# Two token halves for the last group's second FFN layer and what follows it, with new instruction orders on four engines

## What was changed

For the last group alone, `hidden` of layer 1, `gelu`, `hid_low`, `down`, `ffn_out`, `ffn_moments`, the root and `result` take a half `h` of 256 tokens; the other groups pass `None` and keep their full width. The turns of the two banks, formerly arithmetic, are now a list. On all four compute engines calls trade places. `keep_busy(2)` adds two matmuls ahead of the first transpose; on ScalarE the softplus of group 3 stands ahead of the first `silu`, and the table load that it had to itself is left out. The diff, cut to its core:

```diff
+        def half_cols(h):
+            return slice(0, GW) if h is None else slice(h * GW // 2, (h + 1) * GW // 2)
+        def tiles(h):
+            return range(GT) if h is None else range(h * GT // 2, (h + 1) * GT // 2)
+        turns = []
+        for b in range(B):
+            last = (b + 1) * BG - 1
+            for layer in range(2):
+                for g in range(b * BG, last + 1):
+                    halves = (0, 1) if layer == 1 and g == G - 1 else (None,)
+                    for h in halves:
+                        for m in range(M):
+                            if layer == 1 and g == last and m == 2:
+                                turns.append(("down", last, 0) if h == 1 else ("down", last - 1, None))
+                            turns.append(("hidden", layer, g, m, h))
+            turns.append(("down", last, 1 if last == G - 1 else None))
...
# hidden: the same eight matmuls, on half_cols(h) of the bank and of the source
+                        mm = product(ps_two[:, turn % 2, half_cols(h)], c, w_his[:, scaled(c):scaled(c) + P],
+                                     src_hi[:, g % BG, k, half_cols(h)], src_lo[:, g % BG, k, half_cols(h)], k == 0,
+                                     k == M - 1, general)
...
# TensorE, the end
-                hidden(1, 3, general, [0])
-                hidden(1, 3, general, [1])
+                hidden(1, 3, general, [0], 0)
+                hidden(1, 3, general, [1], 0)
                 down(2, general)
-                hidden(1, 3, general, [2])
-                hidden(1, 3, general, [3])
-                down(3, general)
+                hidden(1, 3, general, [2], 0)
+                hidden(1, 3, general, [3], 0)
+                hidden(1, 3, general, [0], 1)
+                hidden(1, 3, general, [1], 1)
+                down(3, general, 0)
+                hidden(1, 3, general, [2], 1)
+                hidden(1, 3, general, [3], 1)
+                down(3, general, 1)
...
# VectorE, the end
             ffn_out(2)
             ffn_moments(2)
-            hid_low(1, 3, [2])
+            hid_low(1, 3, [2], 0)
+            hid_low(1, 3, [3], 0)
             result(2)
-            hid_low(1, 3, [3])
-            ffn_out(3)
-            ffn_moments(3)
-            result(3)
+            hid_low(1, 3, [0], 1)
+            ffn_out(3, 0)
+            ffn_moments(3, 0)
+            hid_low(1, 3, [1], 1)
+            hid_low(1, 3, [2], 1)
+            hid_low(1, 3, [3], 1)
+            ffn_out(3, 1)
+            ffn_moments(3, 1)
+            result(3, 0)
+            result(3, 1)
...
# VectorE, the middle (after the change)
             residual(2)
             moments2(2)
+            hid_low(0, 0, [3])
+            hid_low(0, 1, [0])
+            residual(3)
+            moments2(3)
             hid_low(0, 1, [1])
+            hid_low(0, 1, [2])
+            hid_low(0, 1, [3])
             weights_low(3)
-            hid_low(0, 1, [2])
-            residual(3)
             weights_low(4)
-            hid_low(0, 1, [3])
-            moments2(3)
+            weights_low(5)
+            a_low(2)
             hid_low(1, 0, [0])
...
# TensorE, the middle
                 hidden(1, 0, general, [2])
+                a_transpose(2)
                 hidden(1, 0, general, [3])
                 hidden(1, 1, general, [0])
-                a_transpose(2)
                 hidden(1, 1, general, [1])
+                a_transpose(3)
                 up(2, general, [0])
                 up(2, general, [1])
-                a_transpose(3)
                 down(0, general)
...
# ScalarE, before the first silu: weights_scaled(1), weights_scaled(2) and weights_high(2) leave
# the relu_sums and come after silu(0, [1]), up_hi(0, 1) and up_hi(0, 3)
             relu_sums(1, [7])
+            softplus_ln(2)
+            z_positive(2)
+            z_size(3)
             a_high(0)
-            softplus_ln(2)
+            softplus_exp(3)
+            z_positive(3)
+            softplus_ln(3)
             nc.scalar.preload_act_table_set("silu_and_others")
             silu(0, [0])
...
-            nc.scalar.preload_act_table_set("natural_log_exp_and_others")
-            softplus_exp(3)
-            softplus_ln(3)
             nc.scalar.preload_act_table_set("gelu_and_others")
...
# TensorE, ahead of the FFN
+            attn_counter(1)
+            counter(3)
+            a_transpose(0)
+            attn_data(2)
             with pe.If(flag_value() == 0):
```

More of the change, by code:

```diff
@@ L222, in scaled, with hid_index, down_turn @@
             return c - 2 * HID
[L226 to L243, removed]
+        def half_cols(h):
[14 more added lines that the diff above has]
+            turns.append(("down", last, 1 if last == G - 1 else None))
+        hids = [turn[1:] for turn in turns if turn[0] == "hidden"]
+        downs = [turn[1:] for turn in turns if turn[0] == "down"]
+        def hid_index(layer, g, m, h=None):
+            return hids.index((layer, g, m, h))
+        def down_turn(g, h=None):
+            return turns.index(("down", g, h))
         def turn_read(turn):
[L247 to L250, removed]
+            kind, *what = turns[turn]
+            if kind == "down":
+                return down_read, downs.index(tuple(what)) + 1
+            return gelu_done, hids.index(tuple(what)) + 1
         def gate_tile(n):
@@ L372, in _ @@
             row_length(1)
+            softplus_hi(0)
+            rstd_pow(1, 0)
+            softplus_hi(1)
+            rstd_pow(2, 0)
+            rstd_pow(1, 1)
+            row_length(2)
+            softplus_hi(2)
+            rstd_pow(2, 1)
+            row_length(3)
             weights_high(0)
-            softplus_hi(0)
             weights_high(1)
             weights_high(2)
[L377 to L385, removed]
             softplus_hi(3)
             rstd_pow(1, 2)
+            weights_high(3)
+            weights_high(4)
             rstd_pow(1, 3)
@@ L394, in _ @@
             rstd_pow(3, 0)
+            norm3(0)
             rstd_pow(3, 1)
-            norm3(0)
             result(0)
@@ L407, in root, with last_root @@
                 nc.scalar.activation(root0[:, g], base0[:, g], ACT.Sqrt).then_inc(root_ready, 1)
-            def last_root():
-                act.wait_ge(base_ready[3], G)
-                nc.scalar.activation(root3[:], base[:, 2, G - 1], ACT.Sqrt).then_inc(root3_ready, 1)
+            def last_root(h):
+                act.wait_ge(base_ready[3], G + h)
+                t = slice(tiles(h)[0], tiles(h)[-1] + 1)
+                nc.scalar.activation(root3[:, t], base[:, 2, G - 1, t], ACT.Sqrt).then_inc(root3_ready, 1)
             def n_high(g):
@@ L492, in up_hi, with gelu @@
                                      scale=1.0 / LO_SCALE).then_inc(up_hi_ready, 1)
-            def gelu(layer, g, ms=range(M)):
+            def gelu(layer, g, ms=range(M), h=None):
                 dst = (he_hi, ho_hi)[layer]
@@ L498, in gelu @@
                 for m in ms:
-                    n = hid_index(layer, g, m)
-                    src = ps_two[:, hid_turn(n) % 2]
+                    n = hid_index(layer, g, m, h)
+                    src = ps_two[:, turns.index(("hidden", layer, g, m, h)) % 2, half_cols(h)]
                     act.wait_ge(hid_ready, n + 1)
-                    nc.scalar.activation(dst[:, g % BG, m], src, ACT.Gelu,
+                    nc.scalar.activation(dst[:, g % BG, m, half_cols(h)], src, ACT.Gelu,
                                          scale=scale[:, m:m + 1]).then_inc(hid_hi_ready, 1)
@@ L517, in _ @@
             root(2)
+            attn_weights_high()
+            relu_sums(0, [2])
             root(3)
-            relu_sums(0, [2])
-            attn_weights_high()
             relu_sums(0, [3])
-            weights_scaled(1)
+            weights_high(1)
             relu_sums(0, [4])
@@ L526, in _ @@
             n_high(2)
+            z_positive(0)
+            relu_sums(0, [6])
             n_high(3)
+            relu_sums(0, [7])
             nc.scalar.preload_act_table_set("natural_log_exp_and_others")
             softplus_exp(0)
-            relu_sums(0, [6])
-            z_positive(0)
-            relu_sums(0, [7])
             softplus_ln(0)
@@ L535, in _ @@
             z_size(1)
+            relu_sums(1, [1])
             softplus_exp(1)
+            relu_sums(1, [2])
+            softplus_ln(1)
+            relu_sums(1, [3])
             z_positive(1)
[L538 to L543, removed]
             relu_sums(1, [4])
-            weights_high(2)
             relu_sums(1, [5])
             z_size(2)
+            softplus_exp(2)
             relu_sums(1, [6])
-            softplus_exp(2)
             relu_sums(1, [7])
+            softplus_ln(2)
+            z_positive(2)
+            z_size(3)
             a_high(0)
-            softplus_ln(2)
+            softplus_exp(3)
+            z_positive(3)
+            softplus_ln(3)
             nc.scalar.preload_act_table_set("silu_and_others")
             silu(0, [0])
```

(205 more changed lines are left out.)

32 lines of the change are left out of this document (12 added, 20 removed).

## What the kernel has to compute

```python
# attention part
normed = data * rsqrt(max(sum(data * data), 1e-12))
sim = einsum('bnd,bmd->bnm', normed, normed)
counter = softplus(sum(relu(sim), -1) @ W1 + b1)
attn = concatenate([data, counter], -1) @ W2
# FFN part: ternary weights, one scale per output feature
h = silu((x @ w1.T) * s1) * ((x @ w2.T) * s2)        # 128 -> 512
h = gelu((h @ h1.T) * t1)                             # 512 -> 512
h = gelu((h @ h2.T) * t2)                             # 512 -> 512
ffn = (h @ w3.T) * s3                                 # 512 -> 128
# block
x = x + layernorm(attn(layernorm(x)))
x = x + layernorm(ffn(layernorm(x)))
```

## Baseline

| | before |
|---|---|
| time, median of 3 | 141.22 us (141.17 to 141.34) |
| profiled execution: time / span | 141.28 / 139.4 us |
| TensorE busy | 119.5 us (86%) |
| VectorE busy | 110.4 us (79%) |
| ScalarE busy | 107.4 us (77%) |
| GpSimd busy | 46.8 us (34%) |
| chain that ended last | PE 34%, DVE 32%, ACT 17%, issue 7%, POOL 5%, DMA 2% |

### Profiler output for the unedited kernel

The page is one execution under the profiler, slowest core; times in us unless marked ns, Lnnn a source line. Parts: engine busy times, 40 slices in busy tenths (PEclk is TensorE's granted clock), DMA queues, the critical chain, the costliest instruction groups (busy, mean ns, idle before and its releaser), DMA issues.

```text
span 139.4 us, 2320 instructions
## 1 busy us (share of the span) xinstructions
PE 119.5 (86%) x722; PEld 60.6 (43%) x722; DVE 110.4 (79%) x348; ACT 107.4 (77%) x173; POOL 46.8 (34%) x72
## 2 busy tenths in 40 slices
PE   6858999889956989899999994999989999999600
PEld 2333376545524523544444443645533444464500
DVE  0989999477998889999999995698518877459790
ACT  3137999999997999997777698499999777773700
POOL 2000591097173002300337996000000034997100
PEclk9999999999999999999999999999999999999975
DMA  4999200000000000000000000000000000012202
GB/s 154 291 289 392 83 0 5 0 0 2 0 0 0 5 0 0 0 2 5 0 0 2 0 0 0 5 0 0 0 0 9 0 0 0 0 75 76 79 5 80
DMA packets 3758, 5.43 MB, mean 39 GB/s; under 512 B 416, under 2 KB 1824, under 8 KB 3744
## 3 DMA queue, kind: packets, MB, share of 16 engines
q1 hardware_dynamic: 3744, 5.25, 11.3%
HBM read 4.20 MB, written 1.05 MB: 38 GB/s over the span
## 4 chain that ended last, share of the span: by engine, by line
PE 34%; DVE 32%; ACT 17%; issue 7%; POOL 5%; DMA 2%; DVEq 0%
PE ps_two L727 9%; PE ps_two L730 9%; DVE stats L937 6%; ACT silu_f L482 4%; ACT relu_sink L425 4%; DVE he_lo L1038 4%; DVE x L1019 3%; PE ps_up L659 3%; DVE w_lo L1112 3%; PE ps_up L661 2%; PE ps_up L660 2%; POOL nrm L326 2%; DVE ho_lo L1061 2%; DVE mv L940 2%; DMA x<-data 2%
## 5 line engine op out<-in xcount | busy, mean ns | idle before, releaser
L317 POOL TENSOR_TENSOR rstd<-base,neg_half 128x4 f32<-128x4 f32 x11 | 14.1, 1280 | 48.6 <-DVE base L946 48.5
L727 PE MATMUL ps_two<-ho_hi,w_hi 128*128 128x512 f16 x64 | 24.2, 379 | 1.3 <-ACT gelu_f L506 1.2
L727 PE MATMUL ps_two<-he_hi,w_hi 128*128 128x512 f16 x64 | 24.3, 379 | 0.1
L730 PE MATMUL ps_two<-he_lo,w_his 128*128 128x512 f16 x64 | 24.3, 379 | 0.0
L730 PE MATMUL ps_two<-ho_lo,w_his 128*128 128x512 f16 x64 | 24.2, 379 | 0.0
L506 ACT ACTIVATE gelu_f<-ps_two,colk 128x512 f32<-128x512 f32 x32 | 21.9, 684 | 0.5 <-DVE sink L1038 0.5
L425 ACT ACTIVATE relu_sink<-ps_up 128x1024 f32<-128x1024 f32 x16 | 16.4, 1024 | 1.2 <-PE ps_up L661 1.1
L502 ACT ACTIVATE ho_hi<-ps_two,colk 128x512 f16<-128x512 f32 x16 | 11.0, 687 | 7.3 <-PE ps_two L730 7.3
L1038 DVE CUSTOM_DVE_ANT_0 ho_lo<-gelu_f,ho_hi 128x512 f16<-128x512 f32 x16 | 11.3, 717 | 5.2 <-ACT gelu_f L506 5.2
L502 ACT ACTIVATE he_hi<-ps_two,colk 128x512 f16<-128x512 f32 x16 | 11.0, 688 | 4.2 <-PE ps_two L730 4.1
L1061 DVE SCALAR_TENSOR_TENSOR ho_lo<-ho_hi,gate_f 128x512 f16<-128x512 f16 x16 | 10.9, 709 | 4.1 <-ACT ho_hi L491 4.1
(11 more groups left out here) (124 smaller groups left out, 260.7 us busy)
## 6 DMA issues: line engine op xcount, KB each, us to landing
wf<-h_w SPq DMA_DIRECT2D x2, 1024.0 KB, 9.1
x<-data SPq DMA_DIRECT2D x4, 256.0 KB, 3.2
wf<-up_w SPq DMA_DIRECT2D x1, 512.0 KB, 5.4
out<-x SPq DMA_DIRECT2D x2, 256.0 KB, 2.5
out<-x SPq DMA_DIRECT2D x4, 128.0 KB, 2.3
wf<-w_w SPq DMA_DIRECT2D x1, 256.0 KB, 10.4
aw<-attn_w SPq DMA_DIRECT2D x1, 128.0 KB, 3.7
ident<-identity SPq DMA_DIRECT2D x1, 64.0 KB, 3.1
```

The lines of the kernel that those rows point to most:

```text
L317: nc.gpsimd.tensor_tensor(rstd[:, n - 1, g], base[:, n - 1, g], neg_half[:, 0:GT], ALU.pow).then_inc(rstd_ready[n], 1)
L727: nc.tensor.matmul(dst, w_hi[:, w], hi, start=first, stop=False)
L730: return nc.tensor.matmul(dst, w_for_lo, lo, start=False, stop=last)
```

## Forecast, written ahead of the run

The prediction took ScalarE to set the pace up to about 60 us, then TensorE, then a serial chain at the end. It summed 1.2 + 1.2 + 1.0 = 3.4 us, from 141.2 to 137.8 us, between 135.6 and 140.7.

## Measured

The kernel now needs 1.4% more time.

| | before | after |
|---|---|---|
| time, median of 10 | 141.29 us | 144.0 us |
| ratio, 95% interval | | 1.0143 (1.0092 to 1.0195) |
| profiled execution: time / span | 141.28 / 139.4 us | 144.92 / 143.1 us |
| busy: TensorE / VectorE / ScalarE / GpSimd | 119.5 / 110.4 / 107.4 / 46.8 us | 123.1 / 112.5 / 108.7 / 51.2 us |

The change makes the kernel slower.

The account below looks back on a forecast made before the run.

Parts of the forecast that it names:

- End: Final serial chain through ScalarE, VectorE and TensorE: half-width steps save 2.1 us, less 0.9 and 0.2 us; net 1.0 us won.
- Middle: From 60 us on: GpSimd finishes group 3's normalisation early enough that 1.2 us of TensorE's 1.8 us gap goes.
- Front: Up to about 60 us, where ScalarE is full: one table load of 1.28 us goes, winning about 1.2 us.
- The rival named in the forecast: Front: first silu and hidden layer some 3 us later, 84 us gap stays, about 143 us; slower had chance 0.13.

## Afterwards

### Why the prediction was wrong

The forecast was 137.8 us, 3.4 below before. The changed kernel takes 1.0143 times the time before, 2.0 us more. The cause is in two parts of like size. The halves, run alone on the old orders, cost 0.71% (1.0 us; interval 0.35 to 1.07%), as 1.5 us of waits for a free bank at the half-width blocks eat what their shorter steps save. The new orders, run alone with the old end, cost 0.54% (0.8 us; 0.02 to 1.06%), mainly because the transpose of group 3 waits for a GpSimd normalisation that the new place made slower.

**End: forecast 1.0 us won, measured 1.0 lost.** The forecast set 2.1 us saved by half-width steps against 0.9 for the first half's last product and 0.2 for a second reciprocal. The savings behind the last hidden block were sized well. From ScalarE's read of it to the scaling of the product 0.92 us were saved (2.79 to 1.87) and from there to the last result 0.78 (3.93 to 3.15), 1.7 together where the forecast had 2.1 less 0.2. The extra 0.9 us of the first half's last product was counted too. The step that failed is the silent one, that half-width hidden blocks keep TensorE as full as full-width ones. A full block is 1.73 us of TensorE and 1.27 of ScalarE. A half block is 0.87 us of TensorE, but two passes of ScalarE still take 0.84, since a pass shrinks only from 0.69 to 0.47. With two banks in turns, TensorE must then wait for ScalarE's read at nearly every half block, and these came 0.98 to 1.07 us apart. With the halves alone the stretch from the last full block to the last block grew by 2.5 us, 1.5 of them these gaps and 0.9 the product: against the 1.7 saved, 0.8 lost in the trace, for 1.0 in the measured times. With the halves alone and four banks in turns the half blocks came 0.87 us apart and the stretch shrank by 1.47 us. Yet the trace kept only 0.34 us of that, as the last product then waited 1.3 us for VectorE's list; the measured times, 1.0014 of the kernel before with an interval from 0.9953 to 1.0076, against 1.0071 with two banks, can't tell that from no gain.

**Middle: forecast 1.2 us won, measured a loss.** The forecast was that group 3's residual and moments, moved ahead on VectorE, would let GpSimd finish early enough for most of TensorE's 1.8 us gap to go. The mechanism began so: GpSimd's normalisation of group 3 started at 77.99 instead of 82.65 us. But its four tiles took 7.2 us instead of 3.1, so they ended only 0.5 us sooner. The step that failed is "early enough": it holds only if the tiles take at the new place what they took at the old one. There three weight low parts and six hidden low parts now run on VectorE almost without a gap. Without the three weight low parts the tiles took 1.74 us and the kernel 1.0019 times the time before, with 2.9 us less work on VectorE; with these calls moved to a place after the tiles 1.73 us, and 1.0079 times, since the gates then waited for them. The Trainium skill's "SBUF — State Buffer", section "Who interferes with whom", says that a VectorE instruction with two SBUF inputs contends with a GpSimd instruction that reads SBUF. The trace agrees: the tile beside the weight low parts took 2.88 us, the one beside an operation with one input in PSUM 0.45.

What made this delay dear is the second edit of the same region: the transpose that waits for the tiles had moved ahead of two up blocks that need nothing from it. The forecast counted on most of the wait being gone and gave this move no price. TensorE idled 2.4 us with 1.7 us of ready work behind it in its list, and in the profiled run the clock then stood at its half level for about 3.4 us. With this one call put back, and all else as changed, the kernel took 1.0035 times the time before (0.9995 to 1.0075): about 1.5 of the 2.0 us, some 0.6 to 2.4 by the intervals. No other single move tested brought as much. It can exceed the net loss of the orders, because other moves win something: in that run the second block of group 3's first hidden layer was read at 109.72 us, for 110.33 before.

**Front: forecast 1.2 us won, measured none.** The forecast was that ScalarE, being full there, gains the 1.28 us of a table load that goes. The load did go, and ScalarE's busy time from 40 to 50 us fell from 9.22 to 8.19 us. But at 66 us the changed kernel was 0.17 us late. The step that failed is that time freed on ScalarE is time won. VectorE was at 8.71 of 10 us there before and at 9.56 after, and the first gate came at 46.72 for 45.65 us although the first silu came 0.18 us sooner: residual, moments and a scaling of other groups now stand ahead of it in VectorE's list. ScalarE then waited 0.42 us for that gate and 1.04 us for a transpose that had itself waited 0.65 us for VectorE's normalisation. A rival stands beside this: three weight conversions of 1.05 us each (at 46.02, 51.75 and 55.10) were moved in between the first silu and the first gelu, and the forecast gave them no price ("only moved"). No run here isolated this part, so how the loss divides stays open.

The rival named in the forecast, a first silu 3 us later, didn't happen; its remark that the gap near 84 us could stay did.

### What to carry to other kernels

A duration read from a trace holds for what ran beside it: GpSimd's tile is 0.45 us or 2.9 depending on VectorE's list, so a plan that starts such work earlier must look at what VectorE does at the new time. In an in-order list, put the call with the uncertain wait behind work that is ready; here one transpose in the wrong place cost about 1.5 of the 2.0 us. When a unit is halved, compare the fixed parts of its consumer with the halved producer, and count the buffers between them: here two banks kept full blocks at 1.73 us, their time on TensorE, but half ones came 0.98 to 1.07 us apart for 0.87.

### What the runs showed of the hardware that was not expected

GpSimd was held across several VectorE instructions in a row, not only for one: a tile that took 0.45 us elsewhere took 2.88 us, from just after the start of three weight low parts (77.77) to just after their end (80.72). VectorE seems to lose too: a hidden low part that takes 0.69 us took 1.09 at 65.17 us, beside a GpSimd weight conversion at 64.90 that took 0.83 us, for 0.61 before the change.

After the 2.4 us gap TensorE's granted clock was 0.50, the 1.2 GHz level, from 86 to 88 us and back at 1.00 from 89. In the run with the transpose put back, with a gap of 0.6 us, it stayed at 1.00. Before the change a gap of 1.8 us at the same place had left it at 1.00. In the run with the orders alone the gap was 2.4 us again and the clock fell again. Shorter gaps were followed by either level: the 1.2 us wait ahead of the first up block, at 44 us, was followed by 0.50 for about 4 us in the trace of the four-bank kernel and by 1.00 in the traces of the kernel before and of the halves alone, where the code up to there is the same. That the gap caused the drop was not tested by itself. In the two traces the first block of group 3's first hidden layer was read at 111.34 us with the call moved and at 107.99 with it put back; 1.8 of these 3.35 us are the longer gap; the rest is near the 1.7 us that 3.4 us at half the clock lose by estimate.
